# Scaling the gathered rows on two engines, and a look-up with its masks at fixed places

### What is the reference?

```python
z = h @ W.T
s_src = z @ w1
s_dst = z @ w2
e = jax.nn.leaky_relu(s_src[src] + s_dst[dst], negative_slope=0.01)
rel_alpha = rel_emb[etype, 0]
m = jax.ops.segment_max(e, dst, num_segments=n)
num = jnp.exp(e - m[dst])
den = jax.ops.segment_sum(num, dst, num_segments=n)
w_e = (rel_alpha * num / den[dst])[:, None]
h_agg = jax.ops.segment_sum(w_e * z[src], dst, num_segments=n)
```

### Which lines change?

The look-up: the place of a mask no longer goes by the pair's number but by the group's, `s % 2` with s the group's slot in the turn. It is thus a constant in the code of each slot, and the matmuls and the mask's instruction carry a fixed address. So that a mask isn't overwritten too early, VectorE keeps three registers: before the first mask of a group it waits until TensorE has read all pairs up to the group before last (`behind_2`), before a further mask of the same group until TensorE has read the one just made (`need` = c).

The sums: GpSimd multiplies tiles 6 and 7 only. ScalarE multiplies tiles 0 to 5, with an activation for each tile that copies 128 columns and scales them by the edges' weights, a column of `rel` chosen by a register. It raises `s_col` after the last of them, and waits once for `s_w_`, the weights, ahead of its loop.

```diff
+        BY_ACT = 6
...
                         e.sem_inc(note["pool"], 1)
-                        e.tensor_tensor(rows[:, s, :, 0:F], rows[:, s, :, 0:F],
-                                        rel[:, bass.ds(i * (SLOTS * TILES) + s * TILES, TILES)].unsqueeze(2
-                                        ).to_broadcast([P, TILES, F]), ALU.mult).then_inc(s_scaled, 1)
+                        e.tensor_tensor(rows[:, s, BY_ACT:TILES, 0:F], rows[:, s, BY_ACT:TILES, 0:F],
+                                        rel[:, bass.ds(i * (SLOTS * TILES) + (s * TILES + BY_ACT), TILES - BY_ACT)
+                                            ].unsqueeze(2).to_broadcast([P, TILES - BY_ACT, F]), ALU.mult
+                                        ).then_inc(s_scaled, 1)
...
                 e.wait_ge(s_num, 1)
+                e.wait_ge(s_w_, 1)
                 with e.Fori(0, TURNS) as i:
                     for s in range(SLOTS):
                         e.wait_ge(s_rows[s], (i + 1) * 16)
                         e.sem_inc(note["act"], 1)
-                        e.copy(rows[:, s, :, F], s_all[:, bass.ds(i * (SLOTS * TILES) + s * TILES, TILES)]
-                               ).then_inc(s_col, 1)
+                        e.copy(rows[:, s, :, F], s_all[:, bass.ds(i * (SLOTS * TILES) + s * TILES, TILES)])
+                        for t in range(BY_ACT):
+                            ins = e.activation(rows[:, s, t, 0:F], rows[:, s, t, 0:F], ACT.Copy,
+                                               scale=rel[:, bass.ds(i * (SLOTS * TILES) + (s * TILES + t), 1)])
+                        ins.then_inc(s_col, 1)
...
-                mask_side = e.alloc_register("l0_pe_mask_side")
                 regs = turn_registers(e, "l0_pe")
-                e.sem_inc(s_look, 2)
+                e.sem_inc(s_look, 1)
...
                             e.reg_add(c, c, 1)
-                            e.reg_alu(mask_side, c, 1, op=ALU.bitwise_and)
                             e.wait_ge(s_ot, c)
                             e.sem_inc(note["pe"], 1)
-                            at = e.snap(mask_side, min_val=0, max_val=1) * GE
+                            at = (s % 2) * GE
                             for t in range(TILES):
                                 to = (s % 2) * LOOK + 3 * t
-                                ins = e.matmul(bank[h][:, to:to + 3], lhsT=mask_t[:, bass.ds(at + t * P, P)],
+                                ins = e.matmul(bank[h][:, to:to + 3], lhsT=mask_t[:, at + t * P:at + (t + 1) * P],
...
-                c = counter(e, "l0_dve_masks")
-                side = e.alloc_register("l0_dve_side")
+                c = counter(e, "l0_dve_masks", 1)
+                need, behind_1, behind_2 = (e.alloc_register("l0_dve_" + n) for n in ("need", "behind1", "behind2"))
+                for r in (need, behind_1, behind_2):
+                    e.reg_mov(r, 1)
...
                         with e.Fori(lo, hi) as b:
+                            e.wait_ge(s_look, need)
+                            e.sem_inc(note["dve"], 1)
+                            e.tensor_scalar(mask_t[:, (s % 2) * GE:(s % 2 + 1) * GE], dst_bc[:, s, :],
+                                            node_id[:, bass.ds(b, 1)], None, ALU.is_equal).then_inc(s_ot, 1)
                             e.reg_add(c, c, 1)
-                            e.reg_alu(side, c, 1, op=ALU.bitwise_and)
-                            e.wait_ge(s_look, c)
-                            e.sem_inc(note["dve"], 1)
-                            e.tensor_scalar(mask_t[:, bass.ds(e.snap(side, min_val=0, max_val=1) * GE, GE)],
-                                            dst_bc[:, s, :], node_id[:, bass.ds(b, 1)], None, ALU.is_equal
-                                            ).then_inc(s_ot, 1)
+                            e.reg_mov(need, c)
+                        e.reg_mov(behind_2, behind_1)
+                        e.reg_mov(behind_1, c)
+                        e.reg_mov(need, behind_2)
                         e.drain().then_inc(s_bcf[s], 1)
```

### What does the profiler show before the change?

One profiled execution on the slowest core, in us unless ns is written; L12 is line 12 of the kernel. 1 busy time (PEld: TensorE's weight loads), 2 busy tenths in 40 slices (PEclk: granted clock), 3 DMA queues, 4 the chain that ended last, 5 costly groups with the idle time before them and its releaser, 6 DMA issues. The chain is left out here.

```text
span 9086.6 us, 142024 instructions
## 1 busy us (share of the span) xinstructions
PE 7316.5 (81%) x36451; PEld 4454.8 (49%) x36452; DVE 3635.6 (40%) x5857; ACT 2187.3 (24%) x2963; POOL 5913.6 (65%) x5492
## 2 busy tenths in 40 slices
PE   1998888888888835467769999999998888888786
PEld 1554444444444423356654444444445665566564
DVE  5887777775444322366661100000002332232333
ACT  4012334566555500000000000000001223323232
POOL 4887887877777600054456676766765777777775
PEclk6999999999999955598999999999998999999998
DMA  4233445566566633243349999999996222222222
GB/s 120 61 104 120 144 155 175 192 217 227 206 213 221 213 107 93 78 137 126 119 154 329 332 329 337 336 337 333 339 338 207 78 76 77 78 77 77 76 77 66
DMA packets 565596, 1608.54 MB, mean 177 GB/s; under 512 B 115426, under 2 KB 313986, under 8 KB 521807
## 3 DMA queue, kind: packets, MB, share of 16 engines
q1 hardware_dynamic: 383332, 1239.32, 39.4%
q0 software_dynamic: 178752, 364.79, 13.6%
q10 hardware_dynamic: 3312, 1.94, 0.1%
HBM read 1122.61 MB, written 483.04 MB: 177 GB/s over the span
## 5 line engine op out<-in xcount | busy, mean ns | idle before, releaser
L895 PE MATMUL wide<-ring 128*128 128x392 bf16 x14112 | 2505.5, 339 | 506.9 <-DVE ring L823 256.0
L496 POOL DMA_INDIRECT z_got<-z_table,z_idx x1568 | 2100.5, 1340 | 595.8 <-issue 426.7
L895 PEld LDWEIGHTS wide<-ring 128*128 128x128 bf16 x14112 | 1408.8, 100 | 1603.3 <-issue 861.0
L1790 POOL DMA_INDIRECT sorted_recs<-dn_rec_in,type_f x1568 | 1523.2, 971 | 724.0 <-issue 446.2
L1881 POOL DMA_INDIRECT l_rows<-h_table,l_recs x1568 | 1567.5, 1000 | 519.9 <-issue 477.2
L1064 POOL TENSOR_TENSOR rows<-rows,rel 128x1024 f32<-128x1024 f32 x196 | 406.5, 2074 | 1128.5 <-DVEq L1433 720.4
L1605 PE MATMUL wide<-stream,X 128*128 128x512 f32 (+1 forms) x2548 | 1046.4, 570 | 23.3 <-DVE X L1731 18.1
L371 PE MATMUL wide<-l_rows,l_onehot 128*128 128x128 f32 x3904 | 577.9, 309 | 373.0 <-DVE X L384 372.9
L1980 DVE TENSOR_TENSOR l_rows<-l_filters,l_rows 128x1024 f32<-128x1024 f32 x196 | 240.3, 1226 | 1338.0 <-DMA l_rows<-h_table,l_recs 1312.8
L1270 PE MATMUL wide<-rows,onehot 128*128 128x130 f32 x3904 | 572.8, 299 | 251.0 <-DVE onehot L377 229.5
L1605 PEld LDWEIGHTS wide<-stream,X 128*128 128x128 f32 x2548 | 467.7, 191 | 568.1 <-issue 548.1
(11 more groups left out here) (302 smaller groups left out, 6346.4 us busy)
## 6 DMA issues: line engine op xcount, KB each, us to landing
stream<-w_dense SPq DMA_DIRECT2D x252, 1792.0 KB, 9.4
stream<-c_dense SPq DMA_DIRECT2D x84, 1792.0 KB, 8.9
z_edges<-z_got POOLq DMA_DIRECT2D x196, 520.0 KB
rows<-z_edges SPq DMA_DIRECT2D x196, 520.0 KB
c_dense<-A SPq DMA_DIRECT2D x49, 1568.0 KB
w_dense<-A SPq DMA_DIRECT2D x49, 1568.0 KB
c_dense<-H SPq DMA_DIRECT2D x49, 1568.0 KB
w_dense<-H SPq DMA_DIRECT2D x49, 1568.0 KB
```

Source lines behind the costliest of these rows:

```text
L496: e.indirect_dma_start(out=z_got[:, s, t, :], out_offset=None, in_=z_table, in_offset=bass.IndirectOffsetOnAxis(ap=z_idx[:, s, t:t + 1], a ...
L895: ins = e.matmul(banks[:, bass.ds(to[v], 1), int(m > 0), 0:WC].rearrange("p a x -> p (a x)"), lhsT=slots[:, k, m * P:(m + 1) * P], rhs=slo ...
L1790: e.indirect_dma_start(out=sorted_recs, out_offset=bass.IndirectOffsetOnAxis(ap=pos_i[:, g * TILES + t:g * TILES + t + 1], axis=0), in_=re ...
```

### What were the times without the change?

| | us |
|---|---|
| median of three runs | 9108.75 (9094.84 to 9110.55) |
| the profiled execution, its own time | 9088.31 |
| its span, first to last instruction | 9086.6 |
| the look-up, first to last matmul of L1187 | 3252.6 to 3797.5 |
| the sums, first to last matmul of L1270 | 3885.7 to 4705.3 |

### What was predicted before the run?

Look-up taken as bound by TensorE's register instructions, sums by GpSimd and VectorE's one-hots taking turns. 9088 - 160 - 186 = 8742 us, set at 8755 because the shown runs' median lies 20 us higher; range 8695 to 8865.

### Did it help?

The edit saved 3.9% of the run time.

The changed kernel takes 8746.67 us (median of four runs, 8739.11 to 8751.45) against 9109.08 us (four runs, 9094.84 to 9110.55): the ratio is 0.9605, with an interval of 0.9588 to 0.9621. The forecast was 8755 us.

| us, from the traces | before | forecast | after |
|---|---|---|---|
| look-up, first to last matmul | 545 | 385 (-160) | 347 (-198) |
| sums, first to last matmul | 820 | 634 (-186) | 666 (-154) |
| the profiled execution | 9088.31 | 8742 | 8739.11 |

What follows compares the result with a forecast made beforehand.

Steps and rivals of the forecast that it cites:

- What bounded the stages: Look-up: register instructions between TensorE's matmuls, 160 us to gain; sums: GpSimd and one-hots taking turns, 186 us.
- VectorE's sequencer next in the look-up: Look-up after the change: VectorE's instruction sequence, 341 to 410 us, sets the pace above TensorE's 362; 385 taken.
- A second mask: Look-up: 48 second masks of a group wait until TensorE has read the one before, 1.7 us each, 82 us.
- The allowance for engines that wait for each other at turns: Look-up: VectorE's middle of 376 us raised to 385 because VectorE and TensorE also wait for each other at turns.
- The step that failed: Look-up: 0.027 us a matmul doubled to 0.05 for the 1.2 GHz clock, so eight matmuls take 0.53 us.
- TensorE's floor of 362 us: Look-up: TensorE alone needs 244 pairs of 1.13 us plus 86 us; used as the stage's lower bound.
- a remaining loss of 22 us: Sums: what GpSimd's shortened instruction still costs the one-hots, half of 43 us, on top of 612 us.
- most that can be had: Sums: with no one-hot loss at all, 820 us fall to 612, a largest possible gain of 208 us.
- Masks do not wait for TensorE in every group: Look-up rival: the new wait binds every pair, 476 us for the stage, 8833 us in all; chance 0.14.
- ScalarE did not take GpSimd's place: Sums rival: ScalarE's activations become the limit, about 700 us for the stage, 8808 us in all; chance 0.14.
- An activation is far from 0.77 us: Slower rival, sums: from 0.77 us an activation the look-up's gain is used up; 9245 us at 0.9; chance 0.02.
- transfers did not bind: Rival for both stages: they wait for their transfers and the time stays at 9090 to 9110 us; chance 0.03.

Runs made afterwards that it cites:

- Experiment 3: Changed kernel, but TensorE takes the mask's place from a register again, with the new waits kept; look-up 559.3 us, whole 8946.76 us.
- experiment 6: Changed kernel, but GpSimd also multiplies 768 spare elements that nobody reads after its two tiles; sums 761.7 us, whole 8833.63 us.
- experiment 8: Changed kernel, but in the sums TensorE loads the next turn's ranges ahead of the last group's matmuls; sums 645.3 us, whole 8715.8 us.
- experiment 10: Changed kernel, but ScalarE scales all eight tiles and GpSimd only passes its semaphore on; sums 661.1 us, whole 8717.44 us.
- experiment 5: Changed kernel with two more semaphore instructions on TensorE ahead of each pair's matmuls in the look-up; look-up 375.8 us, whole 8758.4 us.
- both_ahead: Changed kernel with next-turn loads moved ahead on TensorE in the sums and on VectorE in the look-up; 8713.12 us, ratio 0.9595.
- ahead_act8: Changed kernel with both next-turn loads moved ahead and all eight tiles scaled by ScalarE; 8698.76 us, ratio 0.958.

### Why the prediction held, and where its terms failed

**What bounded the stages: right.** Experiment 3 brings the look-up's loss back with the register instructions alone, and experiment 6 brings back 96 of the sums' 154 us with GpSimd's hold alone. The instructions on both lines are as forecast.

**VectorE's sequencer next in the look-up: right as a mechanism, every term too dear.** Forecast were 385 us, with bounds of 362 and 430; 347 came, below both. Term by term:

- Group to group 1.07 to 1.37 us, middle 1.22; measured 1.167: 10 us of the 38.
- A second mask 1.7 us; measured 1.40: 14 us. Of its four pieces the mask (0.49) and TensorE's start (0.78 - 0.49 = 0.29 after it) were right; the matmuls took 0.37, not 0.53, and the way back 0.25, not 0.38.
- The turn's end 1.0 to 1.2 us; measured 1.06: 2 us.
- The allowance for engines that wait for each other at turns, 9 us: nothing of the kind remained. The 347 us are the terms of VectorE's sum.

The step that failed is the one that doubled 0.027 us a matmul because the clock is half. Eight matmuls took 0.35 us at a clock of 1.00 in the earlier trace rows and 0.37 us at 0.50 after: (0.37 - 0.17) / 7 = 0.028 us a matmul at either level. So it is not the array's clock that spaces such short matmuls, as it does those of 130 columns in the sums (0.112 and 0.218 us, experiment 6). The Trainium skill, "Advanced Engine Details and Errata", section "Clock Domains", says that TensorE's sequencer keeps its 1.2 GHz whatever the array is granted; the durations of 0.35 and 0.37 us agree with that. This step made TensorE's floor of 362 us, used as a bound, too high as well: 244 x 0.16 = 39 us of it were not there.

**The sums: the mechanism right, a term missing.** 634 us were 244 pairs of 2.51 us and a remaining loss of 22 us. Now a pair takes 2.55 us, 244 x 2.55 = 622, and 48 turns' ends take 0.74 us more each, 36 us; together 658 of the 666. The second term was not in the sum. The prediction had priced a turn's load on both engines in the look-up and put the same load at nothing in the sums, without a reason. Before, TensorE's wait for one-hots covered it at 21 of the 48 turns' ends and at 26 not (experiment 8): a cost that in part showed already, and shows at every turn when its cover goes. Moving the load ahead takes some 0.42 us a turn away, 20 us of the stage. The remaining loss of the one-hots was 348.3 - 488 x 0.685 = 14 us instead of 22, and by experiment 10 hardly any of it is on the path.

The prediction also put the whole loss down to the one-hots and passed over the clock of 0.93 in the earlier trace rows. By experiment 6 the turn-taking itself is worth 96 us; of the other 58 us some 37 at most go with the clock. Why the clock fell is open: it is not the sum of TensorE's waits, for these are 247.0 us in experiment 6, at a clock of 0.99, and 251.0 before, at 0.93. The "most that can be had", 208 us, was taken against undisturbed pairs and so held the shares of the clock and of the turns' ends without naming them.

**GpSimd's instruction: within its bounds.** 689 ns on average, its waits for one-hots included, and 604 ns at the least; the forecast's hold was 0.44 us, with up to 1.0 allowed. A quarter of the elements thus takes more than a quarter of the time.

**ScalarE: one term outside its bounds, the sum right.** An activation takes 388 ns, above the upper row's 367. But six take 1.86 us, (1.86 - 0.39) / 5 = 0.29 us from start to start, since one begins while the last still runs. A group is 1.97 us on ScalarE (3697.10 to 3699.07); 2.1 to 2.6 were forecast. The Trainium skill, "ScalarE: Activation LUTs", section "What ACT_TABLE_LOAD costs", gives 186 ns + 0.833 ns a column, 93 ns more for an operand given as a column, and an overlap of 93 ns back to back. By these figures 128 columns come to 386 ns, and to 293 from start to start, an estimate from that page, with which the trace's 388 and 294 agree.

**The rivals.** Masks do not wait for TensorE in every group (experiment 5). ScalarE did not take GpSimd's place; the sign that the prediction had named for it, ScalarE's name in TensorE's waits, did come up with 40.7 us, and was false (experiment 8). An activation is far from 0.77 us, and both stages moved, so transfers did not bind.

### What carries over to other kernels?

Where a queue of short instructions sets the pace, count the instructions of the queue and not the work (here 0.09 us for a semaphore instruction on VectorE, 0.15 on TensorE, and 0.10 for a register instruction between TensorE's matmuls): the mask's 0.49 us stands almost wholly beside them. When a wait goes, list what it covered, above all loads and loop code at the ends of turns, and move those to where the queue still waits; on the queue that was the bound the move gained 4 us here, on the other 14 to 20. A releaser's name in a view of waits is an inference: the same gap under two names, or a name that goes when only another engine's queue is changed, says that the engine's own queue is the cause.

### What did the runs show of the hardware that was not expected?

Matmuls of three columns follow one another in 0.027 to 0.028 us at both levels of the clock, 1.2 and 2.4 GHz (eight in 0.37 and 0.35 us); those of 130 columns in 32-bit floats in 0.218 and 0.112 us.

A stage with waits can pay twice: in the sums before, TensorE's clock fell to the 1.2 GHz level 22 times behind waits of about 1 to 1.8 us, though not behind every such wait, and it ran on at that level when its work came. After, with waits of 141.6 us in all, it does not fall once within the stage; in experiment 6, with 247.0 us, it fell 4 times.

In the two kernels in which GpSimd does not multiply in the sums, the last stage, 2 ms later and the same code, is 11 us or more shorter: 4367 and 4369 us from the end of the sums to the end, against 4380 to 4393 us in the twelve others. GpSimd's gathers there have a median of 944 ns, against 952 to 955 in the twelve others; 8 ns in 1568 of them are 12.5 us (both_ahead, then ahead_act8; duration ns min/median/max):

```profile
L1906 POOL DMA_INDIRECT l_rows<-h_table,l_recs x1568: 947/952/1972, 6610.3 to 8654.3; - x196
```

```profile
L1903 POOL DMA_INDIRECT l_rows<-h_table,l_recs x1568: 940/944/1956, 6607.0 to 8638.7; - x196
```

Why is open; GpSimd's program is shorter by the instructions of the multiplication, and nothing else differs there.
